# Graph layer with residual norm: 15 instead of 12 of 125 edge tiles take their source columns by copies, and VectorE loads half of its next list ahead of a wait

### What is the reference?

```python
h_nodes = silu(x @ node_W1 + node_b1) @ node_W2 + node_b2
h_edges = silu(edge_attr @ edge_W1 + edge_b1) @ edge_W2 + edge_b2
msg_in = concatenate([h_nodes[dst], h_nodes[src], h_edges])
msgs = silu(msg_in @ msg_W1 + msg_b1) @ msg_W2 + msg_b2
agg = segment_sum(msgs, dst) / maximum(counts, 1)
upd = silu(concatenate([x, agg]) @ upd_W1 + upd_b1) @ upd_W2 + upd_b2
out = layernorm(x + layernorm_affine(x + upd))
```

### What does the change do?

Three more units per round take their fifth tile by copies: 15 instead of 12 of the 125 tiles of a round, so 110 instead of 113 gathers. VectorE copies 66 and ScalarE 62 of a tile's 128 columns (before 53 and 75). `colbuf` has five buffers. VectorE's chunk, read and copied in one piece before, is read in two halves: the first right ahead of the copies as before, the second at the end of the copies of the unit before, ahead of the sums. The lists lie in `to_ab`, the staging tiles of the head, instead of in tiles of their own, and so SyncE loads them after both tables are stored.

```diff
-SPECIAL = [1, 3, 5, 7, 9, 11, 13, 15, 17, 19, 21, 23]
-COLS = dict(vector=53, scalar=75)
-COLBUF = 4
+SPECIAL = [1, 2, 4, 6, 7, 9, 11, 12, 14, 16, 17, 19, 21, 22, 24]
+COLS = dict(vector=66, scalar=62)
+COLBUF = 5
...
-LOAD = dict(vector=32, scalar=40)
+LOAD = dict(vector=40, scalar=40)
...
-    lists = {who: sb("columns_for_" + who, [1, LEADIN + ROUND, LOAD[who]], I32) for who in COLS}
...
+    lists, at = {}, 0
+    for who in COLS:
+        words = (LEADIN + ROUND) * LOAD[who]
+        lists[who] = to_ab[0:1, :, :, :, :].rearrange("o s t q n -> o (s t q n)").bitcast(I32)[:, at:at + words]\
+            .rearrange("o (k n) -> o k n", n=LOAD[who])
+        at += words
...
     def sync_first(eng):
 
         eng.wait_ge(s_stl, 16 * len(COLS))
+        a_table_stored(eng)
+        for i in range(SR):
+            eng.wait_ge(s_stb[i], 16 * stores(PAIRS, i))
         load_list(eng, 0, 0, LEADIN, lead_in)
         load_list(eng, LEADIN, LEADIN, HALF_AT, list_in[0])
-        a_table_stored(eng)
...
         for chunk in range(LEADIN):
-            starts_v = loaded_columns(eng, "vector", chunk)
-            copied_columns(eng, "vector", eng.tensor_copy, chunk, starts_v).then_inc(col_ok["vector"], 1)
+            ahead_v = loaded_columns(eng, "vector", chunk, 1, 2)
+            starts_v = loaded_columns(eng, "vector", chunk, 0, 2)
+            copied_columns(eng, "vector", eng.tensor_copy, chunk, starts_v, 0, 2)
+            copied_columns(eng, "vector", eng.tensor_copy, chunk, ahead_v, 1, 2).then_inc(col_ok["vector"], 1)
...
             if i + 1 < ROUND:
                 front(i + 1)
-            if i in (0, HALF_AT):
-                wait_alone(eng, list_in[i // HALF_AT], 32 * r + 32)
-            starts_v = loaded_columns(eng, "vector", i + LEADIN)
-            copied_columns(eng, "vector", eng.tensor_copy, i + LEADIN, starts_v).then_inc(col_ok["vector"], 1)
+            if i == 0:
+                wait_alone(eng, list_in[0], 32 * r + 32)
+                ahead_v = loaded_columns(eng, "vector", LEADIN, 1, 2)
+            starts_v = loaded_columns(eng, "vector", i + LEADIN, 0, 2)
+            copied_columns(eng, "vector", eng.tensor_copy, i + LEADIN, starts_v, 0, 2)
+            copied_columns(eng, "vector", eng.tensor_copy, i + LEADIN, ahead_v, 1, 2).then_inc(col_ok["vector"], 1)
+            if i + 1 < ROUND:
+                if i + 1 == HALF_AT:
+                    wait_alone(eng, list_in[1], 32 * r + 32)
+                ahead_v = loaded_columns(eng, "vector", i + 1 + LEADIN, 1, 2)
             if i >= 1:
                 add_sums(i - 1)
```

More of the change, by code:

```diff
@@ L138, in program @@
     to_ab = sb("to_ab", [P, SR, 2, 2 * GJ, H], F32)
+    lists, at = {}, 0
[4 more added lines that the diff above has]
+        at += words
+    assert at <= SR * 2 * 2 * GJ * H
     pad = sb("pad", [W, H], F32)
```

### What does the profiler show before the change?

How to read it: one execution, slowest core, us unless ns; L and a number is a source line. 1 busy time by engine, 2 the same in 40 slices (tenths; PEclk the granted TensorE clock), 3 DMA queues, 4 the chain that set the end, 5 groups by cost and what they waited for, 6 DMA issues and landing times.

```text
span 3641.5 us, 93978 instructions
## 1 busy us (share of the span) xinstructions
PE 2929.7 (80%) x16224; PEld 2249.1 (62%) x16224; DVE 2668.5 (73%) x19337; ACT 3114.2 (86%) x24583; POOL 2699.4 (74%) x2848
## 2 busy tenths in 40 slices
PE   4888887887888878887788878778879888778785
PEld 2666666665666656665666666656666666566563
DVE  4777777777778677678677777786776786776876
ACT  4998898888888888889888888889888898888885
POOL 4777777777777777777777777777777777777773
PEclk7886777767767777678777676787676776787876
DMA  7444354444444444444444444444444444434441
GB/s 226 90 98 101 77 109 93 84 100 95 94 99 94 83 100 91 98 100 90 98 89 86 101 95 94 100 91 96 88 91 98 100 90 99 95 80 101 95 94 43
DMA packets 257329, 350.11 MB, mean 96 GB/s; under 512 B 105688, under 2 KB 193069, under 8 KB 246862
## 3 DMA queue, kind: packets, MB, share of 16 engines
q1 hardware_dynamic: 163340, 245.92, 31.4%
q0 software_dynamic: 91424, 95.97, 14.3%
q10 hardware_dynamic: 1954, 2.14, 0.2%
HBM read 330.76 MB, written 13.01 MB: 94 GB/s over the span
## 4 chain that ended last, share of the span: by engine, by line
POOL 48%; issue 17%; PE 16%; ACT 10%; DMA 6%; DVE 3%; ACTq 1%; DVEq 0%; SPq 0%
POOL b_ring L773 48%; ACT colbuf L621 7%; DMA b_ring<-b_table,src 6%; PE p_pre L668 5%; PE p_pre L674 3%; PE p_sum L683 3%; PE p_hid L782 2%; ACT comb L694 2%; PE p_pre L677 1%; ACT msg L688 1%; DMA work<-in_xT 1%; ACTq L606 0%; DVE p_last L926 0%; PE p_last L894 0%; DVE colbuf L621 0%
## 5 line engine op out<-in xcount | busy, mean ns | idle before, releaser
L773 POOL DMA_INDIRECT b_ring<-b_table,src x2825 | 2677.0, 948 | 864.1 <-issue 846.2
L621 ACT COPY colbuf<-shared 64x4 uint8 x22644 | 2269.9, 190 | 64.5 <-issue 50.4
L621 DVE COPY colbuf<-shared 64x4 uint8 x16001 | 1269.8, 194 | 308.5 <-issue 299.0
L668 PEld LDWEIGHTS p_pre<-wa_ring,comb 128*128 128x128 f32 x6250 | 1026.2, 249 | 454.0 <-issue 429.4
L668 PE MATMUL p_pre<-wa_ring,comb 128*128 128x64 f32 x6250 | 1076.0, 336 | 261.2 <-DVE comb L845 91.5
L683 PEld LDWEIGHTS p_sum<-hot_ring,msg 128*65 128x65 f32 x6250 | 613.8, 181 | 347.7 <-ACT msg L688 159.7
L674 PE MATMUL p_pre<-b_ring,ident 128*128 128x320 f32 (+1 forms) x1250 | 614.6, 583 | 253.9 <-DMA b_ring<-b_table,src 250.4
L683 PE MATMUL p_sum<-hot_ring,msg 128*65 128x64 f32 x6250 | 638.4, 267 | 105.3 <-ACT msg L688 103.6
L694 ACT ACTIVATE comb<-p_hid,b_e 64x320 f32<-64x320 f32 x1250 | 652.6, 522 | 36.2 <-PE p_hid L782 27.7
L782 PE MATMUL p_hid<-e_ring,w_e 128*128 128x320 f32 x1250 | 630.2, 599 | 11.3 <-DMA e_ring<-in_edgeT 11.3
L688 ACT ACTIVATE msg<-p_pre 128x320 f32<-128x320 f32 x625 | 273.5, 438 | 364.8 <-PE p_pre L674 186.7
(11 more groups left out here) (106 smaller groups left out, 583.6 us busy)
## 6 DMA issues: line engine op xcount, KB each, us to landing
e_ring<-in_edgeT SPq DMA_DIRECT2D x250, 320.0 KB
shared<-in_dst_row SPq DMA_DIRECT2D x125, 640.0 KB
b_ring<-b_table,src POOLq DMA_INDIRECT x2825
e_ring<-in_edgeT SPq DMA_DIRECT2D x50, 400.0 KB
shared<-in_dst_row SPq DMA_DIRECT2D x25, 800.0 KB
wa_ring<-a_table SPq DMA_DIRECT2D x625, 16.0 KB
work<-in_xT SPq DMA_DIRECT2D x25, 250.0 KB
work<-in_x SPq DMA_DIRECT2D x25, 250.0 KB
```

Source lines behind the costliest of these rows:

```text
L621: end = copy(colbuf[:, special % COLBUF, at:at + 1].bitcast(U8), of[j])
L668: return eng.matmul(p_pre[:, i % 2, k * H:(k + 1) * H], comb[:, i % 2, k * P:(k + 1) * P], wa_ring[:, i % RING, :], start=k == 0, stop=False)
L773: eng.indirect_dma_start(b_ring[:, b_slot(i), k, :], None, b_table, bass.IndirectOffsetOnAxis(ap=src[:, u * TILES + k:u * TILES + k + 1], ...
```

### How long did it take before?

| | before |
|---|---|
| time, median of 3 runs | 3644.51 us (3641.93 to 3645.95) |
| the profiled execution: time / span | 3643.39 us / 3641.5 us |
| TensorE (PE) busy | 2929.7 us, 80% |
| VectorE (DVE) busy | 2668.5 us, 73% |
| ScalarE (ACT) busy | 3114.2 us, 86% |
| GpSimd (POOL) busy | 2699.4 us, 74% |
| mean granted TensorE clock | 0.745 of full speed |
| chain that ended last, by engine | POOL 48%, issue 17%, PE 16%, ACT 10%, DMA 6%, DVE 3% |

### Faster or slower?

Run time went up by 12.4%.

The changed kernel takes 4095.03 us (median of 8 runs, 4093.95 to 4099.54), the kernel before 3642.88 us beside it: 12.4% slower, ratio 1.1243 with a 95% interval of 1.1231 to 1.1255. The prediction had the direction; its 3820 us is 275 us short, and the time lies outside its range.

What follows compares the result with a forecast made beforehand. VectorE was to replace GpSimd as the bound: 5.06 + 0.36 + 0.6 = 6.0 us per unit, 625 units plus 100 us giving 3860 us, put at 3820 us for overlap; 8 times in 10 between 3600 and 3940.

Steps and rivals of the forecast that it cites:

- the size of VectorE's unit: VectorE's time per unit in the loop after the change: 5.06 + 0.36 + 0.6 = 6.0 us, over GpSimd's 5.51.
- 5.06 for reads and copies: VectorE's address loads and copies per unit: the lead-in's 3.25 us per chunk of 25 copies, scaled to 39.6 copies.
- 0.36 for the rest of the stream: What a full VectorE loop unit that waits for nothing (3.61 us) takes over the lead-in's 3.25 us per chunk.
- 0.6 for node updates: Node updates on VectorE, about 0.6 us per unit: its busy time less its four loop operations and the head.
- an overlap that was taken off the sum: Some of the 0.36 us and of the node updates overlaps VectorE's address loads, so 3860 us was put at 3820.
- head and tail: Time of the kernel outside the loop's gathers and their issue, about 100 us, added to 625 units of 6.0 us.
- GpSimd's gathers are the bound, 1.253 us each; 75 fewer would give 3547 us: Before the change, GpSimd's gathers run one behind the other; if still the bound with 2750, the kernel ends near 3547 us.
- ScalarE, with 755 copies more, is busy 5.1 us per unit and stays under GpSimd: ScalarE gets 37.2 instead of 36 copies per unit at 0.10 us: busy 3114 to about 3190 us.
- The addresses must be read, that isn't busy time, and VectorE becomes the bound: VectorE's busy 3375 us alone would fit, but address loads, 1.37 us per lead-in chunk, come on top.
- Reading ahead hides time only where VectorE waits for the sums: Loading half the list ahead of VectorE's wait saves nothing when VectorE is late and finds the sums ready; no size given.

### Why was the prediction right in direction and short in size?

The forecast was 3820 us, between 3600 and 3940; the changed kernel takes 4095.03 us. The main cause of the 452 us lost: VectorE's instruction stream became the bound of the loop. Per plain unit (one without a step of the node update) it takes 5.6 us, of which 2.70 us are two reads of 20 addresses from the list into registers, while the engine has only 4.5 us of work; the steps of the node update come on top, and a round takes 158.7 us where GpSimd's gathers need 110 x 1.253 = 137.8. With VectorE's second read and the address arithmetic of its second half left out, and all copies kept, the kernel took 3682.65 us in place of 4095.03.

The step of the prediction that failed is the size of VectorE's unit: it was put at 6.02 us (5.06 for reads and copies, 0.36 for the rest of the stream, 0.6 for node updates) and measured 158.7 / 25 = 6.35 us. Over 625 units that is 206 us of the 280 us between 3820 and the profiled 4100; 43 us are an overlap that was taken off the sum and did not show, and 31 us head and tail. Even the sum without the overlap taken off, 3863 us, was 232 us short.

The balance from runs, each line against the one above:

| | us | |
|---|---|---|
| kernel before | 3643.65 | |
| 3 gathers per round left out | 3550.12 | -93.5 |
| all added copies, each engine reading half a list | 3620.53 | +70.4 |
| ScalarE's second read added | 3682.65 | +62.1 |
| VectorE's second read added: the changed kernel | 4095.03 | +412.4 |

Each line is the price with those above it in place, not that of the part by itself. The 70.4 us also hold what else differs between the two kernels: five buffers, the lists in the staging tiles, first sums that end some 7 us later after the head, and reads that are shorter than before the change (VectorE's one read has 20 words in place of 28, ScalarE's second is missing). These weren't taken apart.

Point by point:

- *GpSimd's gathers are the bound, 1.253 us each; 75 fewer would give 3547 us.* Right: with the gathers alone left out 3550.12 us.
- *ScalarE, with 755 copies more, is busy 5.1 us per unit and stays under GpSimd.* Right for the average, but not enough. Its plain unit rose from 4.94 to 5.22 us, 0.18 us of it idle time: its second read has 20 words in place of 16, and the idle time went when that read was left out. Behind VectorE it hardly shows (ScalarE has 1% of the changed kernel's chain), but once VectorE had room, leaving ScalarE's second read out too gave another 62 us. An average under the bound is no guarantee in a round with longer units.
- *The addresses must be read, that isn't busy time, and VectorE becomes the bound.* Right, and it is the mechanism: VectorE's idle time before the sums changed from waits for TensorE (517.1 us) to the stream's own (432.3 us).
- *5.06 us of reads and copies plus 0.36 us for the rest of the stream, 5.42 us for a plain unit.* Too small: 5.6 us. The 5.06 was the 3.25 us that a chunk took ahead of the loop, scaled by copies; a chunk of the changed kernel takes 5.28 us there. Over 625 units the difference of 0.18 us is 112 us. It isn't the reads, which grew by less than the copies (1.85 to 2.70 us). Besides them the chunk had 3.25 - 1.85 = 1.40 us for 25.4 copies, 55 ns each, and now has 5.28 - 2.70 = 2.58 us for 39.6, 65 ns each. An estimate from the trace fits this: the stream passes six copies in 0.313 us, 52 ns each, while VectorE starts one every 71 ns. So after 25 copies some 7 would be waiting and after 40 some 11, but no read after the change found more than 10 waiting: towards the end of a long chunk the stream is slowed to the pace of the engine. No run tests this.
- *Node updates 0.6 us per unit.* Too small: the round's 158.7 us less 25 x 5.6 leave 0.75 us per unit, 94 us more in all; this holds the start of a round too. The term counted only busy time. In most units with a step of the update VectorE is idle 1.2 to 1.6 us, not 1.05.
- *Head and tail 100 us.* The span less 25 of VectorE's rounds is 4099.9 - 3968.7 = 131 us, 31 more. In the kernel before it was already 3641.5 - 25 x 140.7 = 124 us; the 100 us were what GpSimd's gathers left, which is another measure.
- *3860 us, put at 3820 us because part of it overlaps.* No overlap showed, and the 43 us taken off the unrounded sum of 3863 us were missing. With the three corrections of 112, 94 and 31 us the sum is 4100 us, the span of the profile; it must be, as they are taken from that profile, and it shows only how the miss is divided. The reads and the copies are both passed through one sequencer, and moving a read from one side of the copies to the other left the plain unit at 5.6 us.
- *Reading ahead hides time only where VectorE waits for the sums.* Right for plain units, where it hid nothing. In most units with a step of the node update, and at the end of a round, it does save: with both halves read together ahead of the copies the kernel took 4171.99 us, 77 us more. In the kernel before the change, the list read in halves changed nothing (3643.87 us).

The Trainium skill, Perfetto Trace Analysis, section Sequencer Loop, says that an engine's sequencer pushes an engine instruction into a queue, and that it starts executing a control instruction in its microcode. The trace agrees: a read that began at 2010.39 us and lasted 1.35 us let the queued copies run on to the end of the group at 2011.43, 1.04 us later. Then the engine stood idle, and the sequencer's next instruction (L547) came at 2011.79, after the read. The chain of the changed kernel in that stretch (start us, us, what; L612 is the read, L627 a copy, L864 the sums):

```profile
2009.12 1.37 DVE colbuf L627 x18
2010.49 0.07 DVEq L612
2010.56 0.87 DVE colbuf L627 x9
2011.43 0.36 issue
2011.79 0.02 DVEq L547
2011.81 0.05 issue
2011.86 0.05 DVEq L864
...
2011.96 0.22 DVE agg L864
2012.18 0.40 DVEq L612
```

What remains open: which part of the 412 us is the read and which the address arithmetic, why each copy took longer to pass, and whether 66 columns on VectorE with another split would have paid; none of this was tried.

### What carries over to other kernels?

For an engine fed by many small instructions, add up its instruction stream as well as its busy time: reads of registers, address arithmetic and dispatch never show as busy, and here 2.7 us of reads per unit turned 4.5 us of work into a cycle of 5.6. The sign in the profile is idle time put down to "issue" instead of to another engine, on the engine that has most of the chain, and the same idle time in every unit of one kind. Before moving work from the bounding engine to another, run the kernel with that work simply left out: here it would have shown 93.5 us to be won, to be held against 0.85 us more of reads and 14 more copies in each of 625 units.

### What did the runs show of the hardware?

A read of a list into registers costs by the word: on VectorE 1.350 us for 20 words and 1.850 us for 28 (medians), so 62.5 ns per word and 0.10 us besides, nearly as much as the 71 ns (start to start) of the 64-row copy that each address serves. Reads of 12 and 16 words, 0.85 and 1.09 us, lie on the same line. Two reads in place of one cost only the 0.10 us more. When a read began behind copies in the changed kernel, 3 to 10 of them, 8 in the median, had still to start, and in plain units the last ended 0.4 to 1.1 us (0.79 in the median) after the read began. So a read of 1.35 us wasn't hidden behind them. TensorE's granted clock fell from 0.745 to 0.705 of full speed on the average while its matmuls came less often (16,374 in 4099.9 us, before 16,224 in 3641.5); its 6250 second-layer matmuls took 351 ns each in place of 336. TensorE wasn't on the chain for more than 7%, so no part of the loss is put down to this.
